# First attention of a four-layer graph network: row deviations on ScalarE, a maximum scan that shifts itself, another order on VectorE

### Which function is being tuned?

```python
src = src[argsort(dst)]; dst = sort(dst)
d  = gelu(layer_norm(gelu(layer_norm(edge_attr @ Wd1 + bd1)) @ Wd2 + bd2))
w1, w2, w3 = x @ W1, x @ W2, x @ W3
logits  = w1[dst] - w2[src] + d
seg_max = segment_max(logits, dst)
e       = exp(logits - seg_max[dst])
out     = segment_sum(e / segment_sum(e, dst)[dst] * (w3[src] + d), dst)
x = layernorm(x + out)
...     # three more graph layers follow
```

### Which lines change?

The maximum scan now takes the larger first and adds `anew` of the next edge after it, so that `T` at an edge is already the shifted maximum that the following edge starts from. TensorE then adds `-T` (a product with a negated identity) to the logits in PSUM, and ScalarE takes `relu(x)` and `relu(-x)` of the result, which are the two differences with their sign turned; the exponentials take scale -1. Three VectorE passes per lane are gone. VectorE normalises only the half of the edge rows that is stored (`N1`), and masks the other half with the product of the deviation and the mask (`dl`). VectorE's centring of step q comes ahead of the weighing of step q-1. TensorE's program is a loop now, and the products with `z` run over all 128 rows with a half of zeros, where before each lane used 64 rows.

```diff
-        twice = g.sb("twice", [P, P])
-        upper = g.sb("upper", [P, P])
+        twice = pairs("twice", [P, P])
+        upper = pairs("upper", [P, P])
+        negated = g.sb("negated", [P, P])
...
 TensorE
-                            if q >= 2:
+                            if again(q):
                                 pe.wait_ge(e["ratio"], 2 * q - 2)
...
-                        z = k.z[:, q * CE:(q + 1) * CE]
-                        rows = low, high
+                        z = k.z[:, bass.ds(q * CE, CE)]
                         for b in range(2):
                             pe.wait_ge(e["ends"], last_of(q, b))
-                            reuse(pe, e["diffs"], 2 * q)
+                            reuse(pe, e["fell"], 2 * q)
...
-                            t.matmul(pL[b][:, :], twice[rows[b], :], z[rows[b], :], start=False, stop=True,
+                            t.matmul(pL[b][:, :], twice[b][:, :], z, start=False, stop=True,
...
-                            t.matmul(pV[b][:, :], upper[rows[b], :], z[rows[b], :], start=False, stop=True,
+                            t.matmul(pV[b][:, :], upper[b][:, :], z, start=False, stop=True,
...
+                    if q is not None:
+                        for b in range(2):
+                            pe.wait_ge(e["maxed"], last_of(q, b))
+                            t.matmul(pL[b][:, :], negated[:, :], T[b][:, 0:CE], start=False, stop=True,
+                                     skip_group_check=True).then_inc(e["less"], 1)
...
-                for q in range(ITERS + 1):
-                    step(q if q < ITERS else None, q - 1 if q else None, q % 2)
+                by_step(pe, step)
 ScalarE
-                        s.activation(anew[b][:, :], k.same[:, bass.ds((2 * q + b) * CE, CE)], ACT.Copy,
+                        s.activation(anew[b][:, :], k.same[:, bass.ds((2 * q + b) * CE + 1, CE)], ACT.Copy,
...
                     for b in first:
-                        act.wait_ge(e["diffs"], last_of(q, b))
-                        s.activation(A[b][:, :], A[b][:, :], ACT.Exp).then_inc(e["decay"], 1)
+                        act.wait_ge(e["less"], last_of(q, b))
+                        reuse(act, e["summed"], 2 * q)
+                        s.activation(A[b][:, :], pL[b][:, :], ACT.Relu).then_inc(e["rose"], 1)
+                        s.activation(L[b][:, :], pL[b][:, :], ACT.Relu, scale=-1.0).then_inc(e["fell"], 1)
...     # the small logarithm and exponential of zt (L1131, L1135) stand here, as before
                     for b in first:
-                        s.activation(L[b][:, :], L[b][:, :], ACT.Exp).then_inc(e["weights"], 1)
+                        act.wait_ge(e["rose"], last_of(q, b))
+                        s.activation(A[b][:, :], A[b][:, :], ACT.Exp, scale=-1.0).then_inc(e["decay"], 1)
+                    for b in first:
+                        act.wait_ge(e["fell"], last_of(q, b))
+                        s.activation(L[b][:, :], L[b][:, :], ACT.Exp, scale=-1.0).then_inc(e["weights"], 1)
 VectorE
+                    # sum, cen of step q and lane.dve_center(q) stand here, ahead of weighed and summed of step r
...
-                    for b in second:
-                        reuse(dve, e["gram"], 2 * r)
-                        v.tensor_tensor(groups(em[b][:, :], CT), ends(N1[b])[:, :, 1, :],
-                                        over(k.last[:, bass.ds((2 * r + b) * CT, CT)], C), ALU.mult)\
-                            .then_inc(e["masked"], 1)
...
-                        v.tensor_copy(M[b][:, 0:1], M[1 - b][:, CE:CE + 1])
+                        v.tensor_copy(T[b][:, 0:1], T[1 - b][:, CE:CE + 1])
                         dve.wait_ge(e["anew"], last_of(q, b))
-                        v.tensor_tensor_scan(M[b][:, 1:CE + 1], anew[b][:, :], pL[b][:, :], M[1 - b][:, CE:CE + 1],
-                                             ALU.add, ALU.max).then_inc(e["maxed"], 1)
+                        v.tensor_tensor_scan(T[b][:, 1:CE + 1], pL[b][:, :], anew[b][:, :], T[1 - b][:, CE:CE + 1],
+                                             ALU.max, ALU.add).then_inc(e["maxed"], 1)
...
-                    for b in first:
-                        v.tensor_tensor(L[b][:, :], pL[b][:, :], M[b][:, 1:CE + 1], ALU.subtract)
-                        v.tensor_tensor(A[b][:, :], M[b][:, 0:CE], anew[b][:, :], ALU.add).then_inc(e["shifted"], 1)
-                    for b in first:
-                        dve.wait_ge(e["shifted"], last_of(q, b))
-                        v.tensor_tensor(A[b][:, :], A[b][:, :], M[b][:, 1:CE + 1], ALU.subtract)\
-                            .then_inc(e["diffs"], 1)
...
                     for b in first:
                         dve.wait_ge(e["dev"], last_of(q, b))
+                        v.tensor_tensor(dl[b][:, :], st[b][:, 2, :].rearrange("p (t h) -> p t h", h=2)[:, :, 1],
+                                        k.last[:, bass.ds((2 * q + b) * CT, CT)], ALU.mult).then_inc(e["kept"], 1)
+                    for b in first:
                         reuse(dve, s1_out[b], 16 * q)
-                        v.tensor_tensor(groups(N1[b][:, :], 2 * CT), groups(Y[w][b][:, :], 2 * CT),
-                                        over(st[b][:, 2, :], C), ALU.mult).then_inc(e["norm"], 1)
+                        v.tensor_tensor(groups(N1[b][:, :], CT), ends(Y[w][b])[:, :, 0, :],
+                                        over(st[b][:, 2, :].rearrange("p (t h) -> p t h", h=2)[:, :, 0], C), ALU.mult)\
+                            .then_inc(e["norm"], 1)
+                    for b in first:
+                        dve.wait_ge(e["kept"], last_of(q, b))
+                        reuse(dve, e["gram"], 2 * q)
+                        v.tensor_tensor(groups(em[b][:, :], CT), ends(Y[w][b])[:, :, 1, :], over(dl[b][:, :], C),
+                                        ALU.mult).then_inc(e["masked"], 1)
```

More of the change, by code:

```diff
@@ L110, in build @@
         k.ones = k.sb("ones", [P, H])
-        k.same = k.sb("same", [P, EP], BF16)
+        k.same = k.sb("same", [P, EP + 2], BF16)
         k.last = k.sb("last", [P, NT])
@@ L356, in _ @@
                     .then_inc(marked, 1)
+                v.memset(k.same[:, EP:EP + 2], 0.0)
                 v.memset(zero_q[:, :], 0.0)
@@ L937, in attention_stage @@
         L = pairs("L", [P, CE])
-        M = pairs("M", [P, CE + 1])
+        T = pairs("T", [P, CE + 1])
         A = pairs("A", [P, CE])
@@ L941, in attention_stage @@
         Y = both("Y", [P, 2 * CT * C])
-        N1 = pairs("N1", [P, 2 * CT * C])
+        N1 = pairs("N1", [P, CT * C])
         Q = pairs("Q", [P, 2 * CT * C])
@@ L949, in attention_stage @@
         zt = pairs("zt", [P, 3, CT])
+        dl = pairs("dl", [P, CT])
         lower = g.sb("lower", [C, 2, P + 1])
@@ L958, in attention_stage @@
         summing = g.sem("summing"); ones_z = g.sem("ones_z"); lowered = g.sem("lowered"); blank = g.sem("blank")
-        e = {n: g.sem(n) for n in ("starts", "turned", "ends", "anew", "products", "maxed", "diffs", "weights", "decay", "weighed", "summed", "back",
-                                   "shifted", "ratio", "added", "sum", "cen", "sq", "sumsq", "ln", "dev", "norm", "masked",
+        e = {n: g.sem(n) for n in ("starts", "turned", "ends", "anew", "products", "maxed", "less", "rose", "fell", "weights", "decay", "weighed", "summed", "back",
+                                   "kept", "ratio", "added", "sum", "cen", "sq", "sumsq", "ln", "dev", "norm", "masked",
                                    "gram", "lnsum", "sums", "zsum", "zcen", "zsq", "zsumsq", "zln", "zdev", "znorm")}
@@ L997, in edges @@
                             sp.wait_ge(e["norm"], last_of(q, b))
-                            sp.dma_start(one(by_chunk(k.t1), 2 * q + (b + 2 * ITERS)), ends(N1[b])[:, :, 0, :]).then_inc(s1_out[b], 16)
+                            sp.dma_start(one(by_chunk(k.t1), 2 * q + (b + 2 * ITERS)), groups(N1[b][:, :], CT)).then_inc(s1_out[b], 16)
                     if r is not None:
@@ L1074, in step @@
                         lane.pe_gram(pe, r, 1, pG[:, 1, :])
-                pe.wait_ge(e["starts"], 10)
+                    if q is not None:
[3 more added lines that the diff above has]
+                                     skip_group_check=True).then_inc(e["less"], 1)
+                pe.wait_ge(e["starts"], 12)
                 pe.wait_ge(ones_z, 2)
@@ L1094, in step @@
                     for b in first:
-                        reuse(act, e["diffs"], 2 * q)
-                        s.activation(anew[b][:, :], k.same[:, bass.ds((2 * q + b) * CE, CE)], ACT.Copy,
+                        reuse(act, e["maxed"], 2 * q)
+                        s.activation(anew[b][:, :], k.same[:, bass.ds((2 * q + b) * CE + 1, CE)], ACT.Copy,
                                      scale=BIG, bias=-BIG).then_inc(e["anew"], 1)
@@ L1146, in _ @@
                 for b in range(2):
-                    v.memset(M[b][:, :], -BIG).then_inc(e["starts"], 1)
```

(40 more changed lines are left out.)

### Where does the old version spend its time?

How to read it: one execution, slowest core, us unless ns; L and a number is a source line. 1 busy time by engine, 2 the same in 40 slices (tenths; PEclk the granted TensorE clock), 3 DMA queues, 4 the chain that set the end, 5 groups by cost and what they waited for, 6 DMA issues and landing times. The chain is left out here.

```text
span 3765.4 us, 54095 instructions
## 1 busy us (share of the span) xinstructions
PE 2676.3 (71%) x14171; PEld 1797.5 (48%) x14171; DVE 2494.8 (66%) x4553; ACT 1739.3 (46%) x3950; POOL 1871.1 (50%) x1870
## 2 busy tenths in 40 slices
PE   3996666666567778869875768997999988886000
PEld 1553444444456666645533545664566655554000
DVE  4334999999766746648877736665566645767544
ACT  3454444444222246648661125654555645665211
POOL 3001888888376700038860045654544446654776
PEclk9555787878677878879887979988999988987555
DMA  4111334334356746643222545554444432322111
GB/s 114 40 51 54 101 99 111 105 106 108 103 166 174 201 100 132 134 107 109 91 66 70 114 103 142 152 143 140 123 126 127 130 101 82 92 85 64 43 40 30
DMA packets 742883, 393.23 MB, mean 104 GB/s; under 512 B 517090, under 2 KB 649265, under 8 KB 742770
## 3 DMA queue, kind: packets, MB, share of 16 engines
q1 hardware_dynamic: 691582, 333.94, 32.5%
q0 software_dynamic: 51200, 58.03, 6.5%
HBM read 217.18 MB, written 175.64 MB: 104 GB/s over the span
## 5 line engine op out<-in xcount | busy, mean ns | idle before, releaser
L1329 POOL DMA_INDIRECT g_W<-t,g_cols x400 | 445.7, 1114 | 368.8 <-PE g_pS L2874 148.8
L460 POOL DMA_INDIRECT fr_W<-in_x,fr_idx x400 | 495.3, 1238 | 127.1 <-issue 117.2
L1329 POOL DMA_INDIRECT ou_W<-t,ou_cols x200 | 209.4, 1047 | 141.1 <-PE ou_pA L3170 78.4
L1329 POOL DMA_INDIRECT me_W<-t,me_cols x200 | 222.6, 1113 | 93.4 <-issue 54.9
L3090 POOL DMA_INDIRECT out<-ou_F,ou_ways x200 | 201.1, 1006 | 110.9 <-issue 60.5
L3406 POOL DMA_INDIRECT de_V<-t,de_cols x200 | 217.8, 1089 | 54.3 <-issue 46.7
L1046 PE MATMUL at_pL<-at_XF,w_logit 128*128 128x512 f32 x100 | 89.3, 992 | 122.6 <-ACT at_XF L1093 122.6
L1319 POOL COPY de_cols<-pos 128x8 int32 (+1 forms) x25 | 6.2, 249 | 337.8 <-POOLq L85 337.6
L1319 POOL COPY g_cols<-pos 128x8 int32 (+1 forms) x50 | 12.3, 247 | 265.3 <-POOLq L85 265.1
L450 POOL COPY fr_idx<-src 128x8 int32 (+1 forms) x25 | 6.8, 271 | 274.7 <-POOLq L85 274.4
L919 ACT ACTIVATE me_nzt<-me_pXT 128x512 f32<-128x512 f32 x47 | 28.1, 597 | 199.9 <-DMA same_row<-ix_same_bits 78.1
(11 more groups left out here) (617 smaller groups left out, 8783.9 us busy)
## 6 DMA issues: line engine op xcount, KB each, us to landing
mg_y<-wanted SPq DMA_DIRECT2D x50, 256.0 KB
at_nx<-in_x SPq DMA_DIRECT2D x50, 256.0 KB
x<-at_nz SPq DMA_DIRECT2D x50, 256.0 KB
x1T<-at_nzt SPq DMA_DIRECT2D x50, 256.0 KB
t<-up_X SPq DMA_DIRECT2D x100, 128.0 KB
t<-g_HS SPq DMA_DIRECT2D x50, 256.0 KB
t<-g_HD SPq DMA_DIRECT2D x50, 256.0 KB
g_D<-t SPq DMA_DIRECT2D x50, 256.0 KB
```

Of the source, the lines that this page charges most:

```text
L460: self.nc.gpsimd.indirect_dma_start(out=self.W[w][b][:, (2 * t + h) * C:(2 * t + h + 1) * C], out_offset=None, in_=self.table, in_offset=b ...
L1329: nc.gpsimd.indirect_dma_start(out=slot(w, b, t), out_offset=None, in_=table, in_offset=bass.IndirectOffsetOnAxis(ap=cols[w][:, c:c + 1], ...
```

### How long did it take before?

| what | value |
|---|---|
| timed median | 3800.91 us |
| profiled execution, its own time | 3767.24 us |
| its span | 3765.4 us |
| first attention | about 360 to 985 us of the span, 25 steps |
| one step, from a reduction L1178 (630.21 us) to the same of the next step (655.08 us) | 24.87 us |
| VectorE in it: the four centring pairs, L1178 (655.08) to L1189 (659.88) | 4.80 us |
| VectorE: the pair that weighs, L1168 (651.00) to the scan L1172 (652.34) | 1.34 us |
| first copy of the maximum scans L1201 (638.07) to the end of ScalarE's copy L919 (642.67 + 0.58) | 5.2 us |
| the turn and Gram products after that copy, L902 (643.36) to the end of L910 (643.86 + 1.92) | 2.4 us |
| ScalarE: two copies out of PSUM, 512 columns each, L1093 | 1.07 us |
| ScalarE: four small logarithms and exponentials, L1131 and L1135 (649.02 to 649.39 + 0.33) | 0.7 us |
| VectorE: the last pair, L1244 | 0.75 us |

### What was expected?

With VectorE, the old bound, relieved, a ring of waits through VectorE, TensorE and ScalarE was to set the step: about 23 us, 24 with hand-overs, 25.3 likeliest with the lower clock, 10 us more in all; 3811 us, from 3768 to 3850.

### What happened to the run time?

The kernel now needs 3.3% more time.

The changed kernel takes 3922.24 us (median of 10 runs, 3887.95 to 3964.38); the kernel before took 3795.18 us beside it (10 runs, 3770.96 to 3806.22). The ratio is 1.0331, 95% interval 1.0289 to 1.0374: slower by 3.3%, some 127 us. The profiled execution took 3928.16 us.

The account below looks back on a forecast made before the run.

Parts of the forecast that it names:

- the ring: Chain of waits through VectorE, TensorE and ScalarE in each step: about 23 us, 24 with hand-overs, before any lower clock.
- TensorE's calls up to the first finished logits: TensorE's products in each step: six calls until the first logits are finished, 5.2 us.
- the lower clock: TensorE's calls ahead of the scan, after a pause: two or three at this clock add 1.7 to 2.6 us, otherwise none.
- turn and Gram products: TensorE, between ScalarE's copy of the turned nodes and the new product: 1.6 to 2.4 us a step.
- first negated product: TensorE's new product behind the Gram products: 0.9 us a step.
- hand-overs: Between members of the chain of waits in a step: some ten at 0.1 us each.
- VectorE itself would need about 21 us: VectorE alone, after the passes taken from it: a step falls from 24.87 to about 21.1 us.
- freeing VectorE would not arrive as time: Whole stage: doubted that the step falls to VectorE's own 21.1 us; 25.3 us taken as likeliest.
- the expected gain: VectorE's work in a step: six passes less, 3.6 us, and half a normalisation, some 0.5; two tiny products add some 0.3.
- The z products on all rows: TensorE's four calls with z: one call's 0.86 us each, where pairs on half the rows took 2.0 us together.
- My brake on the fast side: GpSimd: 16 gathers a step at 1.24 us with 0.3 us between them, 24.6 us, limit how fast a step gets.

### Why was the prediction wrong, and what the cause is?

I had forecast 3811 us, 0.3% more than the 3800.91 us of the kernel before, with a range from 3768 to 3850; it became 3922 us.

**The main cause** is VectorE's new order together with the new way of the differences through TensorE and ScalarE. VectorE centres the rows of a step for 4.9 us before it weighs the former step, and TensorE may not overwrite the values, nor come to its work behind them, before that weighing. With the weighing put back first and all else as changed, the kernel took 3807.49 us, ratio 1.0009 (0.9962 to 1.0056) to the kernel before; as changed the ratio is 1.0331 (1.0289 to 1.0374).

**Why the order costs that much here:** in the old kernel the order alone made the stage 31 us longer, 656 instead of 625 us (whole time 3829.67 us, ratio 1.0135, 1.0061 to 1.0209, from runs 98 us apart). The rest of the change alone, with the old order, cost nothing clear of the noise (stage 616 us). Together they cost 150 us of the stage (775 us). They close a ring, a chain of waits that ends where it began, because the softmax differences now pass through TensorE and ScalarE: the negated product stands behind all Gram work in TensorE's queue, ScalarE's small exponentials stand behind the Relu passes, VectorE's last product waits for them, and the next centring and weighing come after it. That the ring carries a part of the loss is shown: with the negated product moved ahead of the Gram products the stage was 72 us shorter. One turn of the changed kernel in the trace, from the start of one weighing to the next:

| part | forecast us | measured us |
|---|---|---|
| centring and weighing | 6.1 | 4.90 + 1.36 |
| TensorE's calls up to the first finished logits | 5.2, and 1.7 to 2.6 for the lower clock | 8.32 |
| maximum scan to ScalarE's copy of the turned nodes | 5.2 | 5.81 |
| turn and Gram products | 1.6 to 2.4 | 6.23 |
| first negated product | 0.9 | 1.95 |
| Relu passes | 2.1 | 2.19 |
| small logarithms and exponentials, last VectorE pair | 0.7 + 0.8 | 0.61 + 0.67 |
| hand-overs | 1 | in the above |
| sum | 25.3 as likeliest | 32.04 (mean step 31.1) |

**What was right:** the ring, its members and its order; that VectorE itself would need about 21 us (66.73% of a 31.1 us step is 20.8 us); and that freeing VectorE would not arrive as time. The size was wrong: even with the upper end of each of its terms the sum comes to 27.0 us.

**The step that failed** is the term "turn and Gram products 1.6 to 2.4" us, TensorE's stretch between ScalarE's copy of the turned node rows and the negated product. I took the upper end from the old trace, where this stretch ran without gaps and nothing of the step hung on it. In the turn above it took 6.23 us: three of the eight last Gram records come after gaps of 0.35 to 2.4 us, and VectorE, which I had let pass the mask without a wait, waits 33.1 / 9 = 3.7 us there in each step. Moving the negated product ahead of that stretch gave back 50 us (3872.14 us) and cut VectorE's wait for the small exponentials from 34.0 to 1.5 us in 300. Two smaller terms were too small as well. TensorE's calls up to the first finished logits took 8.32 us, where the likeliest sum held 5.2 and some 1.3 for the lower clock. The first negated product took 1.95 instead of 0.9 us: after the gaps the granted clock is 0.50, 1.2 GHz, and its records have a median of 1057 ns in the changed kernel and of 592 ns with the weighing first. The clock there is the lesser part: without the column sums of the mask that median was 592 ns too, and the step still 29.6 us.

**Where the expected gain went:** even with the weighing first, VectorE works only 85.03 of 100 us instead of 98.70, and the step is 24.4 us instead of 24.7. Some 3.7 us of work less a step became 2.5 us of waiting ahead of VectorE's last product, which needs the small exponentials behind the Relu passes, and 0.9 us for the weights.

**The z products on all rows** were a true cost in work, 3.4 to 4 us instead of 2.0 us for four calls. The page "TensorEngine Tiling (Array Packing)" of the Trainium skill says, under "Key Properties", that separate row tiles can load weights and multiply in parallel; the old trace agrees, with four calls on 64 rows in 2.0 us where one call on 128 rows takes 0.86. But the changed kernel with the old products and TensorE's program written out took 3929.82 us, so this is not what made it slow.

**My brake on the fast side,** the gathers at 24.6 us a step, was no limit in the changed kernel. With the step at 31.1 us GpSimd waited 90 us in 300 for VectorE, and one gather took 1041 ns where it had taken 1236 ns. With the weighing first it is close to one again: a gather took 1181 ns, GpSimd waited 4.2 us in 300 for VectorE, and 16 gathers with 0.3 us between them make 23.7 of the 24.4 us.

**What stays open** is what makes TensorE's gaps. They come in all seven kernels with the centring first, the old one with only that swap among them, and in neither of the two with the weighing first. They stayed with the program written out and the old z products, with the store of the node rows moved, and with the four one-column products of the mask left out, where they only moved to the next turns. So the order brings them on; by what means was not settled, nor how much of the 3.3% would remain without them. That VectorE's wait for the scan is not by itself what costs was shown: with the logits ahead of the values it vanished, and VectorE's wait at the mask grew from 33.1 to 66.8 us in 300, at 3904.72 us.

### What carries over to other kernels?

When work moves from the busiest engine to others, follow the new hand-overs once around: if the moved work stands behind a long stretch in another engine's queue, and the next step's release of a buffer stands behind its result, the stretch has joined the ring, and what delays the release is paid in each step. A release that another engine waits for belongs at the head of the step, with independent work behind it to fill the time that the other engine then takes; here that order was worth 3922.24 against 3807.49 us. Price a stretch that becomes critical as one that can run worse than in the trace where nothing hung on it.

### What did the runs show that I had not expected?

- Two parts of one change that by themselves made the stage 9 us shorter (all but the order) and 31 us longer (the order) made it 150 us longer together.
- TensorE can stand idle for 0.9 to 2.4 us between records of a plain run of matmuls that wait for nothing the profile shows, and in the same stretch VectorE's wait for products whose last record ended at 647.64 us lasted until 654.73 us. The ends of matmul records are modelled; here the waits of the other engines told better when the products were done.
- A gather issued by GpSimd took 1236 ns before, 1181 ns with the weighing first and 1041 ns in the changed kernel, while VectorE was busy 98.70, 85.03 and 66.73 of 100 us. VectorE's share alone does not set it: the old kernel with the centring first had 1179 ns at 95.16 us.
